# The prologue and the last state of a selective scan done by halves of the tokens

## What was changed

The steps, the B and C rows and delta are computed by halves of 512 tokens. The first half's operations are put into units 11 to 15 of the experts' last pass and behind it, with the constants of the scan; their scratch rows and PSUM banks move. The residual addition of the second half is done ahead of the last mix, which then accumulates into x directly. The input of state 0 is formed by VectorE from the row in PSUM, not by ScalarE's copy and GpSimd. The last state's second scan, its output, the sum, the skip term, the transposes, the residual and the variance go by halves, one output half on GpSimd and one on VectorE. The first batch's queries of the second cross attention are issued, and taken by ScalarE, band by band, and the first scores wait for one band. Cut to its core:

```diff
+        def first_query(g):
+            return bank(6 + g % 2)[:, (g // 2) * S:(g // 2 + 1) * S]
...
+            def first_queries(gs):
+                pe.wait_ge(sig("xnt"), 2 * 5 + 1)
+                for g in gs:
+                    if g >= 2:
+                        pe.wait_ge(sig("query_taken"), g - 1)
+                    pe.matmul(first_query(g), WP[:, 1, g, :], XNT[:, 0:S], start=True, stop=True)\
+                        .then_inc(sig("query_part"), 1)
...
-                if i == 0 and g == 0:
+                if i == 0 and L == 1 and b == 0 and g < NG - 1:
+                    pe.wait_ge(sig("query_taken"), g + 1)
+                elif i == 0 and (g == 0 or n == NG - 1):
                     pe.wait_ge(sig("queries"), L * B + b + 1)
...
-            queries(0)
+            if L == 0:
+                queries(0)
+            else:
+                first_queries((0, 1))
...
+            else:
+                first_queries((2, 3))
             queries(1)
...
-                take_queries(0)
+                for g in range(NG):
+                    act.wait_ge(sig("query_part"), g + 1)
+                    ins = act.activation(QP[:, g, 0:S], first_query(g), ACT.Identity, bias=rowbias[:, 1, 0, g:g + 1],
+                                         scale=DH ** -0.5)
+                    if g < NG - 1:
+                        ins.then_inc(sig("query_taken"), 1)
+                    if g == 1:
+                        entry_root(act, ch, 2, 1)
+                ins.then_inc(sig("queries"), 1)
             take_queries(1)
...
                 dve.wait_ge(sig("shifted_scores"), I0 + HG * m + j + 1)
+                if m == 0:
+                    dve.wait_ge(sig("bias_in"), 16 * 4)
                 o = weight_bank(m, j)
...
                     half_turn(pe, 0, 7)
+                if p == 3 and n == 12:
+                    scan_steps_in(pe, 0, SCAN_BANK[0][0])
+                if p == 3 and n == 13:
+                    scan_rows_in(pe, 0, SCAN_BANK[0][1])
+                if p == 3 and n == 15:
+                    scan_delta_in(pe, 0, SCAN_BANK[0][2])
             down(UNITS_MOE // 2 - 1)
...
                 if p == 3 and n == 6:
                     exp_and_ln(act)
                     norm_root(act, ch, 2, tiles_of(0))
+                    act.wait_ge(sig("ssm_in"), 16 * 5)
+                    act.activation(amat[:, :], amat[:, :], ACT.Exp).then_inc(sig("a_exp"), 1)
                 if p == 3 and n == 11:
                     half_take(act, 0, 7)
+                if p == 3 and n == 12:
+                    scan_steps_take(act, 0)
             exp_and_ln(act)
+            scan_softplus(act, ch, 0)
...
-            x = X[:, 4 * half:4 * half + 4, :]
-            dve.wait_ge(sig("mixed"), UPS // 2 * (3 + half))
-            ins = dve.tensor_tensor(x, x, XN[:, 4 * half:4 * half + 4, :], ALU.add)
             if half == 0:
-                ch.link(ins)
-            else:
-                ins.then_inc(sig("x_res"), 1)
-                dve.wait_ge(sig("x_res"), 3)
+                dve.wait_ge(sig("mixed"), UPS // 2 * 3)
+                x = X[:, 0:4, :]
+                ch.link(dve.tensor_tensor(x, x, XN[:, 0:4, :], ALU.add))
...
+            def mix_last(m):
+                dve.wait_ge(sig("mixed"), m)
+                x = X[:, 4:8, :]
+                ch.link(dve.tensor_tensor(x, x, XN[:, 4:8, :], ALU.add))
+                dve.wait_ge(sig("down"), m + 1)
+                for t in range(4):
+                    j = 4 + t
+                    ins = dve.scalar_tensor_tensor(X[:, j, :], bank(6)[:, t * P:(t + 1) * P],
+                                                   gates[:, j, m % NE:m % NE + 1], X[:, j, :], ALU.mult, ALU.add)
+                ins.then_inc(sig("x_res"), 1)
+                dve.wait_ge(sig("x_res"), 3)
...
+                    scan_constants(dve, ch)
+                if p == 3 and n == 13:
+                    scan_rows_head(dve, ch, 0)
+                if p == 3 and n == 14:
+                    scan_rows_tail(dve, ch, 0)
+            scan_positive(dve, ch, 0)
+            mix_last(UNITS_MOE // 2 - 1)
             half_residual(dve, ch, 1)
...
+        BCM, BCL = (VAf[:, 2 * T + HALF + k * HALF // 2:2 * T + HALF + (k + 1) * HALF // 2].bitcast(BF16)
+                    for k in range(2))
...
         def starts(ap):
...
+        def scan_delta_in(pe, half, bk):
+            pe.wait_ge(sig("dti"), half + 1)
+            if half == 0:
+                pe.wait_ge(sig("bc_read"), 1)
+            pe.matmul(bank(bk), wdt[:, :], DTI[:, tokens_of(half)], start=True, stop=True).then_inc(sig("delta_psum"), 1)
...
+            act.wait_ge(sig("dti_psum"), half + 1)
+            act.activation(DTI[:, tokens_of(half)], bank(SCAN_BANK[half][0])[0:DTR, :], ACT.Copy).then_inc(sig("dti"), 1)
+        def scan_softplus(act, ch, half):
+            x = DX[:, tokens_of(half)]
+            act.wait_ge(sig("delta_psum"), half + 1)
+            act.activation(x, bank(SCAN_BANK[half][2]), ACT.Abs, bias=ssmc[:, 0:1]).then_inc(sig("delta_abs"), 1)
+            act.wait_ge(sig("delta_abs"), half + 1)
...
+            act.activation(x, x, ACT.Ln, bias=1.0).then_inc(sig("delta_ln"), 1)
+        def scan_constants(dve, ch):
+            dve.wait_ge(sig("neg_rows"), 16 * 2 * HG)
+            for k in range(3):
+                ins = dve.memset(starts(DA[k]), 0.0)
...
+            dve.wait_ge(sig("a_exp"), 1)
+            dve.memset(ssmc[:, 2:3], 20.0)
+            ch.link(dve.tensor_scalar(amat[:, :], amat[:, :], -1.0, None, ALU.mult))
+        def scan_rows_head(dve, ch, half):
+            t = tokens_of(half)
+            src = bank(SCAN_BANK[half][1])
...
+            dve.wait_ge(sig("delta_abs"), half + 1)
+            dve.wait_ge(sig("bias_parts"), 1)
+            ch.link(dve.tensor_scalar(DELTA[:, tokens_of(half)], bank(SCAN_BANK[half][2]), ssmc[:, 0:1], 0.0,
+                                      ALU.add, ALU.max))
+        def scan_delta(dve, half):
+            t = tokens_of(half)
+            dve.wait_ge(sig("delta_ln"), half + 1)
+            dve.tensor_tensor(DELTA[:, t], DELTA[:, t], DX[:, t], ALU.add).then_inc(sig("delta"), 1)
+            dve.wait_ge(sig("delta"), half + 1)
+        def scan_drive(dve, half):
+            t = tokens_of(half)
+            dve.wait_ge(sig("delta"), half + 1)
+            dve.tensor_tensor(DX[:, t], DELTA[:, t], XNT[:, t], ALU.mult).then_inc(sig("dx"), 1)
...
-                pe.wait_ge(sig("xnt"), 2 * 4 + half + 1)
-                ins = pe.matmul(bank(half)[0:DTR, :], wssm[:, 0:DTR], XNT[:, half * HALF:(half + 1) * HALF],
-                                start=True, stop=True)
-            ins.then_inc(sig("dti_psum"), 1)
...
-                    ins = pe.matmul(bank(4 + half)[32 * i:32 * i + 32, :], wssm[:, DTR:DTR + 2 * NS],
-                                    XNT[:, half * HALF:(half + 1) * HALF], start=True, stop=True,
-                                    skip_group_check=True)
-            ins.then_inc(sig("bc_psum"), 1)
...
-            pe.wait_ge(sig("bc_rows"), 1)
+            scan_steps_in(pe, 1, SCAN_BANK[1][0])
+            scan_rows_in(pe, 1, SCAN_BANK[1][1])
+            scan_delta_in(pe, 1, SCAN_BANK[1][2])
+            pe.wait_ge(sig("bc_rows"), 2)
             def row(k, r):
-                if k:
-                    pe.wait_ge(sig("row_read"), k)
+                if k == 1:
+                    pe.wait_ge(sig("dxb"), 1)
+                elif k:
+                    pe.wait_ge(sig("row_read"), k - 1)
                 project(pe, 0, select[:, r:r + 1].to_broadcast([P, P]), BC, "row_psum")
...
             gather(NS - 2)
-            gather(NS - 1)
-            pe.wait_ge(sig("y_ready"), 1)
             for half in range(2):
+                pe.wait_ge(sig(("last_first", "last_second")[half]), 1)
+                pe.matmul(bank(6 + half), ident[:, :], HC[(NS - 1) % 2][:, half * HALF:(half + 1) * HALF],
+                          start=False, stop=True, skip_group_check=True).then_inc(sig("summed_last"), 1)
+            for half in range(2):
+                pe.wait_ge(sig("y_ready"), half + 1)
                 for j in range(4):
                     t = 4 * half + j
                     ins = pe.transpose(bank(half)[:, j * P:(j + 1) * P], LA[:, t * P:(t + 1) * P], ident[:, :])
                 ins.then_inc(sig("y_turned"), 1)
...
-            act.wait_ge(sig("delta"), 1)
+            act.wait_ge(sig("delta"), 2)
             decay(0)
-            b_copy(0)
+            act.wait_ge(sig("first_log"), 1)
+            act.activation(FIRST_STEP, FIRST_STEP, ACT.Exp, bias=ssmc[:, 2:3]).then_inc(sig("first_exp"), 1)
             act.wait_ge(sig("first_max"), 1)
             first(0)
...
             clamp(0)
-            pool.wait_ge(sig("dx"), 1)
-            spread_input(0)
+            pool.wait_ge(sig("dx"), 2)
...
-            output(NS - 1)
+            last = NS - 1
+            pool.wait_ge(sig("state"), last + 1)
+            pool.wait_ge(sig("row_read"), 2 * NS - 1)
```

(137 more changed lines are left out.)

## The program it belongs to

```python
x = x + self_attention_0(layernorm(x)); x = x + cross_attention_0(layernorm(x), ctx)
# 3: mixture of 8 experts, looped twice
for _ in range(2):
    zn = rmsnorm(z) * norm_w
    cw = top2_gates(zn @ router_w)
    z = z + sum(cw[:, e:e+1] * ((silu(zn @ w1[e]) * (zn @ w3[e])) @ w2[e]) for e in range(8))
x = x + z
# 4: selective scan; u = layernorm(x), 16 states for each of 128 channels, time runs within a batch
proj = u @ W_xproj                       # 64 step columns, 16 B, 16 C
delta = softplus(proj[..., :64] @ W_dt + b_dt)
log_dA = log(clip(exp(clip(delta[..., None] * -exp(A_log), -7, 20)), 1e-7))
R, Rinv = exp(min(cumsum(log_dA), 20)), exp(min(-cumsum(log_dA), 20))
h = R * cumsum(delta * B * u * Rinv)
x = x + einsum('bln,bldn->bld', C, h) + u * D
# 5: cross attention, 16 heads of 8, then 6: a quantised feed-forward
q = (layernorm(x) @ Wq.T + bq) * 8 ** -0.5
x = x + cross_attention_1(q, ctx); x = x + ffn_1(layernorm(x))
```

## The kernel as it stood

| what | value |
|---|---|
| time, median of 3 (lowest, highest) | 622.02 us (621.52, 625.87) |
| the profiled execution's own time / its span | 623.42 us / 621.7 us |
| busy share: PE, DVE, ACT, POOL | 82%, 72%, 42%, 22% |
| 325.0 to 342.0 us, end of the experts: busy PE, DVE, ACT, POOL | 14.54, 7.92, 4.76, 0.00 us; granted clock 1.00 |
| 342.0 to 365.0 us, scan prologue: busy PE, DVE, ACT, POOL | 9.25, 15.00, 8.20, 1.30 us; clock 0.67 |
| 365.0 to 459.6 us, the states: busy PE, DVE, ACT, POOL | 56.31, 92.70, 48.36, 87.48 us; clock 0.77 |
| 459.6 to 482.0 us, end of the scan, first queries: busy PE, DVE, ACT, POOL | 11.45, 6.98, 2.87, 2.32 us; clock 0.63 |

### One profiled run, no edit

One profiled execution on the slowest core, in us unless ns is written; L12 is line 12 of the kernel. 1 busy time (PEld: TensorE's weight loads), 2 busy tenths in 40 slices (PEclk: granted clock), 3 DMA queues, 4 the chain that ended last, 5 costly groups with the idle time before them and its releaser, 6 DMA issues.

```text
span 621.7 us, 8890 instructions
## 1 busy us (share of the span) xinstructions
PE 507.4 (82%) x3146; PEld 291.8 (47%) x3146; DVE 448.4 (72%) x1162; ACT 262.8 (42%) x452; POOL 137.9 (22%) x102
## 2 busy tenths in 40 slices
PE   3997899999999999999998435565774999999533
PEld 1344666665566666666665101122222655555212
DVE  6599666765783566765464589999954778889785
ACT  5531355655542234333242355555401354444552
POOL 8533000000000000400000058999950100000100
PEclk9999799998999999999999756887776899999855
DMA  5000160000100000000000000000001000000001
GB/s 129 25 13 1 55 184 2 1 2 2 44 1 0 1 1 14 22 6 1 0 1 1 1 0 0 0 0 1 2 0 43 1 2 1 2 3 1 2 4 30
DMA packets 10767, 9.25 MB, mean 15 GB/s; under 512 B 2050, under 2 KB 9540, under 8 KB 10724
## 3 DMA queue, kind: packets, MB, share of 16 engines
q1 hardware_dynamic: 10724, 8.69, 5.0%
HBM read 6.98 MB, written 0.52 MB: 12 GB/s over the span
## 4 chain that ended last, share of the span: by engine, by line
PE 63%; DVE 29%; ACT 3%; issue 3%; POOL 1%; DVEq 0%; POOLq 0%; ACTq 0%
PE PS L1117 18%; PE PS L696 9%; PE PS L1143 9%; DVE VA L1605 6%; DVE PS L1592 6%; PE PS L759 5%; DVE PS L1598 3%; PE PS L683 3%; PE PS L744 3%; PE PS L735 3%; PE PS L716 2%; PE PS L450 1%; PE PS L769 1%; PE PS L428 1%; DVE E L557 1%
## 5 line engine op out<-in xcount | busy, mean ns | idle before, releaser
L1117 PE MATMUL PS<-XNT,KSA 128*128 128x512 f32 x256 | 118.0, 595 | 0.0
L906 ACT ACTIVATE E<-PS 128x512 f32<-128x512 f32 x128 | 71.2, 596 | 67.2 <-PE PS L744 41.0
L1131 DVE TENSOR_TENSOR E<-E,PS 128x512 f32<-128x512 f32 x64 | 43.9, 687 | 55.9 <-ACT E L1125 55.5
L1125 ACT ACTIVATE E<-PS 128x512 f32<-128x512 f32 x64 | 38.1, 597 | 104.1 <-PE PS L1117 103.8
L744 PE MATMUL PS<-QM,KP 32*128 32x256 f32 x512 | 81.3, 399 | 0.8 <-ACT E L906 0.8
L696 PE MATMUL PS<-KP,QP 32*128 32x256 f32 x512 | 78.0, 405 | 2.1 <-ACT QP L883 1.7
L1143 PEld LDWEIGHTS PS<-KSA,E 128*128 128x128 f32 x512 | 62.1, 192 | 16.3 <-issue 15.0
L1117 PEld LDWEIGHTS PS<-XNT,KSA 128*128 128x128 f32 x256 | 45.3, 191 | 40.4 <-issue 40.2
L1143 PE MATMUL PS<-KSA,E 128*128 128x128 f32 x512 | 62.4, 275 | 1.3 <-DVE XN L1345 1.3
L287 PE MATMUL PS<-KSA,select 128*128 128x512 bf16 x64 | 26.1, 500 | 44.7 <-ACT KSA L1483 37.7
L961 DVE CUSTOM_DVE_ANT_0 SCR<-PS,KSA 128x256 f32<-128x256 f32 x128 | 46.5, 420 | 22.0 <-PE PS L696 20.9
(11 more groups left out here) (267 smaller groups left out, 822.7 us busy)
## 6 DMA issues: line engine op xcount, KB each, us to landing
KSA<-in_w SPq DMA_DIRECT2D x2, 1024.0 KB, 6.7
X<-in_x SPq DMA_DIRECT2D x2, 256.0 KB, 3.4
SCR<-in_ctxT SPq DMA_DIRECT2D x1, 512.0 KB, 5.5
KP<-OT SPq DMA_DIRECT2D x16, 32.0 KB
SCR<-in_fside SPq DMA_DIRECT2D x1, 512.0 KB, 4.8
KP<-QM SPq DMA_DIRECT2D x16, 32.0 KB
out_x<-X SPq DMA_DIRECT2D x8, 64.0 KB, 1.5
wx<-in_w_x SPq DMA_DIRECT2D x1, 384.0 KB, 6.7
```

The costliest lines, as they stand in the source:

```text
L906: act.activation(slot(m, j), weight_bank(m, j), ACT.Exp).then_inc(sig("exps"), 1)
L1117: ins = pe.matmul(bank(2 * (g % 3) + o), w[:, e, c * P:(c + 1) * P], XNT[:, tokens_of(p)], start=True, stop=True)
L1125: act.activation(E6[:, 4 + g % 2, :], bank(2 * (g % 3)), ACT.Silu).then_inc(sig("silu"), 1)
L1131: dve.tensor_tensor(E6[:, g % 4, :], E6[:, 4 + g % 2, :], bank(2 * (g % 3) + 1), ALU.mult)\
```

## Measured

Run time went down by 1.5%.

The changed kernel takes 612.52 us (median of 4 runs, 612.29 to 613.96) against 622.01 us (621.52 to 625.87): a ratio of 0.9848, 95% interval 0.9817 to 0.9878. The profiled execution took 612.31 us, its span is 610.5 us.

What follows compares the result with a forecast made beforehand. The prediction took the kernel around the change as bound by chains running once through several engines, not one busy engine. Gains of 5.2 + 3.7 + 1.6 = 10.5 us, less half a microsecond for new waits, gave 612.0 us, range 608.5 to 616.0.

Steps and rivals of the forecast that it cites:

- the start: From the end of the last mix to the first product of the states: net gain of 5.2 us.
- the end: End of the scan, with output halved and shared, and gathering, skip term, residual and variance overlapped: gain of 3.7 us.
- the queries: Second cross attention's first queries: scores no longer wait for the full take, one band taken under the other's matmul: 1.6 us.
- half a microsecond for new waits: Whole kernel: half a microsecond taken from the summed gain of 10.5 us for new waits.
- The residual ahead of the last mix takes 0.7 us off the chain: Start of the chain behind the last mix: doing the residual ahead of the mix saves 0.7 us.
- Half a projection pair on the chain gives back about 2.3 us: Ahead of the states: two projections cost 2.84 and 1.90 us over both halves; one half left gives back about 2.3 us.
- VectorE's full-width steps and state 0's input give 2 us each: Ahead of the states: serial 1.24 us steps fall to about 0.65; state 0's input leaves GpSimd's 2.36 us; 2 us each.
- a wait of the second half: Ahead of the states: second half's delta waits between VectorE's serial steps, so they give back only about 2 us.
- The first half's work delays the last pass by 1.8 us: Experts' last pass: two added projections of about 0.9 us each delay it 1.8 us; the third falls into TensorE's wait.
- half of the gathering being hidden under the output: End of the scan: half of the 3.79 us of gathering overlaps the output, part of the 3.7 us gain.
- The states keep their pace: The scan's states: 5.9 us each on VectorE, unchanged.
- the way to the other side that was feared: Last pass: in-order engines wait, costing 8 us or more; GpSimd falls behind, losing 0.2 us a state; about 623 us.

Runs made afterwards that it cites:

- the start alone: Kernel before with only the prologue by halves, first half in the last pass, residual ahead of the last mix, state 0's input on VectorE: 620.22 us.

## Afterwards

### Why the total came out as predicted, and where its steps missed

The main cause of the 9.5 us is at the end of the scan and in the first queries. By the traces the last state by halves gives 5.2 us: its end, from the last product to the transposes for the queries, took 16.8 us before and 11.6 us after. Of this, 3.4 us are steps of one serial chain that are halved or run beside each other, and 1.8 us the last gathering at the full clock. The queries by bands give 2.4 us (14.5 us became 12.1), 1.75 us of it a wait of TensorE that is gone. The start, by far the largest edit, gives 1 to 2 us. Put by itself into the kernel before (622.2 us), the last state by halves took 3.8 us off, the queries by bands 3.6 and the start 2.0.

The forecast was 612.0 us in a range of 608.5 to 616.0. Its sum was 5.2 us for the start, 3.7 for the end and 1.6 for the queries, less half a microsecond for new waits. The start was put 3 to 4 us too high and the other two together 2.1 to 2.3 us too low, and the half microsecond covers part of what is left. So that the total came out within 0.5 us is in good part luck: the forecast was right that each of the three parts gains, but wrong in their sizes and in some of the mechanisms.

- *The residual ahead of the last mix takes 0.7 us off the chain.* Right: the variance followed the mix's end by 0.75 us before (342.03 to 342.78) and by 0.02 us after.
- *Half a projection pair on the chain gives back about 2.3 us.* It gave 0.2 us: from the end of the transposes to the end of the second projection 4.7 us passed before and 4.6 us after. In the kernel before, TensorE went from the transposes straight into the first half's projection, and the clock rose from 0.50 to 1.00 at its end, at about 350 us; the first half's work had brought the clock up for the second's, and had also covered ScalarE's 0.6 us take of the second. Without it TensorE waited 0.8 us for that take and ran all three projections at 0.50, 1.9 to 2.0 us each. With useless matmuls kept running through the idle time they took 1.0 to 1.1 us each, the stretch was 3.2 us shorter, and the kernel took 610.1 us; by the rows of the kernel before I estimate that such filler would save about 1.3 us there too. The other traces agree: in all three with the old start the clock rose within the first projection of the two halves (2.9 to 3.4 us for 1024 tokens), and in all three with the new start and no filler the first two projections of 512 tokens took 1.94 us each. This agrees with what the Trainium skill states in "TensorE: Matmul & The Clock Gate", Part 1, "What's actually happening": an idle array is clocked at 1.2 GHz and returns to 2.4 GHz only after sustained work.
- *VectorE's full-width steps and state 0's input give 2 us each.* Together they gave 2.8 us, not 4 (from the end of the second projection to the first product 14.5 us became 11.75), and by other ways. VectorE's steps on the chain shrank from 9.2 us (352.76 to 361.95) to 3.3 us (354.80 to 358.09), for the first half's were done before and two of the second half's ran beside the third projection. Against that, the third projection (2.0 us) and ScalarE's absolute value behind it (0.7 us) came onto the chain; the forecast had named a wait of the second half there without a price of its own. State 0's input gave nothing where 2 us were forecast, the largest miss of a single step: GpSimd's 2.36 us were on the chain in name only, for VectorE's first scan of 2.30 us ran beside them, and the product waited 0.2 us. With the input alone put back on GpSimd in the changed kernel, the way from the third projection to the first product was 0.7 us shorter. The chain had named the releaser that came last, not what its removal is worth. The Trainium skill ("GPSIMD Engine Reference", section 3) puts GpSimd's elementwise two-input operations at about twice VectorE's time. The rows agree, 2.35 against 1.21 us for the same product, but the slower engine was free and the faster one was not.
- *The first half's work delays the last pass by 1.8 us.* It was 2.6 us (1.85 us net of the residual). The two projections cost 1.0 us each, where 0.9 had been thought, and the third did fall into the wait for the mix. But each of the two following pairs of expert matmuls took 1.9 instead of 1.7 us, and VectorE's bf16 parts, ahead of the last gating product, made the mix 0.2 us late.
- *The end gains 3.7 us, half of the gathering being hidden under the output.* It gains 5.2 us in three of the four traces that have this part, and the gathering was not hidden: it began at 456.42 us, right behind GpSimd's output (456.37), and gathered both halves. It took 2.0 us instead of 3.79 because it ran at 1.00 and no longer at 0.50. The halved second scan, which the forecast did not name, gives another 1.1 us, and the overlap of the residual and the variance, which it had counted on, nothing (6.2 us before and after). The clock's part repeats: in the three traces with the old end the last gathering took 3.8, 3.8 and 2.9 us (in the third the transposes behind it took 1.97 instead of 1.09 us), in the four with the new one 1.9 to 2.0 us. In one of those four, with useless matmuls ahead of the scan, the gathering of the state before was at the low clock and took 3.46 us, and the gain over the kernel before was 4.0 us, close to the forecast, which had been worked out from rows at the low clock.
- *The queries gain 1.6 us.* 2.4 us, and 3.2 us with that part alone. The wait for the take, 1.75 us, is gone. The remainder is the clock again: before, TensorE waited 1.75 us after the first batch's queries, and fell back to 0.50 for 483 to 486 us; after, it works without a pause from 467.2 us and is at 1.00 from about 473 us on. That the pause caused the fall was not tested by itself.
- *The states keep their pace.* Right: 89.98 us in every other trace, against 89.99. So the way to the other side that was feared, 8 us or more in the last pass and 0.2 us a state, did not come about.

The code ahead of the change is the same in all seven kernels, and yet its end lies up to 7 us apart (318.0 to 324.9 us). The traces show the clock behind it. In three of them (the kernel before, the changed kernel, and the last state by halves alone) a matmul of 512 columns at 15 to 16 us took 2.08 us, where it took 1.12 to 1.13 us in the other four, and these three are 3 to 4 us behind by 25 us. In four of the seven, the latest among them, the clock fell to 0.50 twice between 184 and 203 us; in the latest, a group of expert matmuls took 3.08 us there that took 1.98 us in the earliest. The two compared here differ by 2.3 us: the clock is 0.72 before and 0.86 after from 60 to 72 us, which makes 0.7 us, and 0.59 and 1.00 from 152 to 156 us, which makes most of the rest. The profiled execution before, at 623.42 us, was also slower than its median, so the spans differ by 11.2 us and the medians by 9.5. What decides when the clock falls and rises there stays open.

### What to carry to other kernels

Work that is moved off a chain may have been the work that brought TensorE back to its full clock; price the matmuls left behind an idle stretch at the low clock, and look at what covered the copies between them. Before an operation is moved because the chain names it, look at what ran beside it: it is worth only the wait it leaves, and on the engine that takes it over it may cost its full time. Cut both kernels at landmarks of the same instructions, so that a drift ahead of the changed code is not booked to the change.

### What the runs showed of the hardware

The granted clock is the largest source of scatter here. The same f32 projection of 512 columns took 1.0 or 1.9 us. With the same instructions ahead of it, the third projection behind the same 5.3 us of idle time ran at 1.00 in two traces (1.1 us: the start alone, and the changed kernel with state 0's input back on GpSimd) and at 0.50 in one (2.0 us: the changed kernel). Useless matmuls, 6.1 us of them, made the kernel 2.4 us faster.

The clock also fell without a pause of TensorE. With the last state by halves alone, TensorE was busy for all of 186 to 208 us with the same instructions as in the other kernels, and its mean granted clock was 0.84. In the changed kernel with state 0's input back on GpSimd it was 1.00 from 182 to 204 us. What ran ahead of each fall was a row of eight short f32 matmuls of 128 columns, 0.4 to 0.5 us each; the same row was followed by no fall in the second kernel.
